# First chunk of x loaded ahead of the key weights, waves of ones moved, and the order string renewed

## The diff under test

The load of the first chunk of x is issued ahead of that of wk, and its statistics, scaling and turning come ahead of the turning of wk. The waves of ones at the start go from 30 to 27; after the second turning of chunk 0 there are 2 in place of 3; 3 new ones follow the second projection of chunk 0, and 3 the turning of the mini tile of queries. The wait for the identity matrix moves from the turning of weights to the first turning of x. The string `ORDER` is a new one, with differences from its first to its last line.

```diff
--- before.py
+++ after.py
@@ -78,9 +78,9 @@
 HSLOTS = 3
 MAX_SLOTS = 4
 FIRST_ON_DVE, FIRST_ON_ACT = (0, 1), (2, 3)
-WARM_WAVES = 30
-
-WAVES_AFTER = {("beta",): 1, ("xturn", 0, 1): 3}
+WARM_WAVES = 27
+
+WAVES_AFTER = {("beta",): 1, ("xturn", 0, 1): 2, ("project", 0, 1): 3, ("xturn_mini",): 3}
 
 
 PARTS_OF_KEYS = ["q"] + list(range(NT))
@@ -171,11 +171,11 @@
             return steps + [("band", which, n) for n in range(PARTS)]
         return steps + [("bands", which)]
 
-    loads = [("w_load", "wk"), ("x_load", 0), ("w_load", "wq"), ("xqp_load",), ("x_load", 1), ("w_load", "wv"), ("x_load", 2)]
+    loads = [("x_load", 0), ("w_load", "wk"), ("w_load", "wq"), ("xqp_load",), ("x_load", 1), ("w_load", "wv"), ("x_load", 2)]
     loads += [("rows_load",)] + [("x_load", j) for j in range(3, NT)]
-    keys = [("wstat", "wk"), ("stats", 0), ("rstd", 0), ("wscale", "wk"), ("first_scale",), ("wturn", "wk")] + normal(1)
+    keys = [("stats", 0), ("rstd", 0), ("wstat", "wk"), ("first_scale",), ("wscale", "wk")] + turned(0) + [("wturn", "wk")] + normal(1)
     for j in range(NT):
-        keys += turned(j) + (normal(j + 2) if j + 2 < NT else []) + projected(j)
+        keys += (turned(j) if j else []) + (normal(j + 2) if j + 2 < NT else []) + projected(j)
     queries = [("wstat", "wq"), ("beta",)] + normal("q") + [("wscale", "wq"), ("wturn", "wq")] + turned("q") + projected("q")
 
     values = [("wstat", "wv"), ("wscale", "wv"), ("wturn", "wv")]
@@ -210,13 +210,13 @@
 
 
 ORDER = (
-    "lklllkkqkqkllllqqkqqkkkkklvkkkkkkqqqqqkklvqqqkklkkkkkkvkllkkkmevkkkkkkvmkekkkkkkkkmekkkkkkvkmmekkkmk",
-    "kmkmeekkkkkkkmmmkmseksemvvsmmsmppsmvkvmsemvsesvmmmsmvvmvmempspevsevmmmmpsmppsmsmkkspsmmpmspppmsmpsmv",
-    "esvpmvmmvvmmvmmpmvvpvmvmmvvmmvvmvffmvmmevvfmmmmmvfvfsmsmmsfmspesmpsmmspmssvmsvpfsmspsmspsmspsmspsmsp",
-    "msspmssvmmmesmspmsepsmspsmsvmesvvesmppsmpsmmpssfpmsfmffpmsfmsmfsmfmsspmsmpfmsfmsespfesfmfsmespsmspsm",
-    "spsmspsmspsmsmspsespspmmsmpsmspmmspdsspmsspmmspmspmsspmspfsmspmfsdmdssdsffppsmmspsmfsdsfdspdpsspdsps",
-    "sdpspsmspdsfssmpspsdsmpdsspssmmmpmsspmspssmmpssdppmsmmspsmsffsmpmsfdsspmsdpmpmsmspssffsmpfsmspsdsppm",
-    "fmsspmfffsppfmfssffsfspfpssffffssppffpffsffffppfffffffffffff",
+    "lkllllkklqkklqqqqkqvlkkklkvlkkkkkqkqqqkqqkkqvvkkqkkklkkkkvklkkeekkkkvklekkmkkkkkkmmkkkkkkkmkmkkekkkk",
+    "mkmmemkkkkkkkemmmkseksemvvsmmsvmppmsmmvsevsesvmmmsmvvmvmppmesevmsemmpsmppmksspmsmvmksmpmsfppkmpsmsmv",
+    "mvsppmvmpmmmpvvmvmmvvvmvmmmvmvvvmvmmevveffmvmmmmvfvsmsmmsmpsffesmpsmmsmpssvmsfpsmspsmspsmspsmspsmspm",
+    "sspmssmvvmmmsmspmsmpsmspsesvmsmvvesmppsmpsmmpsspfmsfmffmpsfmsefsmfsmspesfmpmsfsmesffpsemmfsmspsfdsps",
+    "mspsmspsespsmsmspsmssmppmsmpsmspmmspmsspesfpsmspsmspsmmpsmpsmsmpsdsmddsfsfmppsdspsdfsmsfmspmpsspdsfs",
+    "dspsdpsssppmfspsdmspsdspsdsmpmsmspsmspsmspssmpsmpmdpmmspsfsmmfsmfpssdpssmpdmmmpsspssfdsfpsmspsfmpfpf",
+    "pfssmmffmssmfffspfssffsspppffffpfssfpsssffpfpffpffffffffffff",
 )
 
 
@@ -1072,7 +1072,6 @@
                 u = unit_of.get(step)
                 if kind == "wturn":
                     name = step[1]
-                    pe.wait_ge(eye_loaded, 16)
                     pe.wait_ge(w_scaled, NC * (number["wscale", name] + 1))
                     bank = own_bank(step)
                     for c in range(NC):
@@ -1089,7 +1088,9 @@
                     waves(WAVES_AFTER.get(step, 0))
                 elif kind == "xturn":
                     _, which, c = step
-                    if which != 0 and c == 0:
+                    if which == 0 and c == 0:
+                        pe.wait_ge(eye_loaded, 16)
+                    elif c == 0:
                         pe.wait_ge(scaled, number["scale", which] + 1)
                     bank = own_bank(step)
                     if which == "q":
@@ -1107,6 +1108,7 @@
                     for c in range(NC):
                         last = nc.tensor.transpose(bank[:, RS * c:RS * (c + 1)], xqp[0:RS, QT, P * c:P * (c + 1)], eye[0:RS, 0:RS])
                     last.then_inc(work_ready, 1)
+                    waves(WAVES_AFTER.get(step, 0))
                 elif kind == "project":
                     _, which, oc = step
                     name = "wq" if which == "q" else "wk"
```

## The program it belongs to

```python
def reference(x, wq, wk, wv, wo, W_r, W_k, W_v, mu_r, mu_k):   # x: 1 x 4096 x 256, 16 heads of 16
    h = layernorm(x)
    q, k, v = h @ wq.T, h @ wk.T, h @ wv.T
    scores = where(causal, heads(q) @ heads(k).T / 4, -10000)
    x = x + merge(softmax(scores) @ heads(v)) @ wo.T
    h = layernorm(x)
    h_prev = shift_by_one_token(h)
    xr, xk = mu_r * h + (1 - mu_r) * h_prev, mu_k * h + (1 - mu_k) * h_prev
    return x + sigmoid(xr @ W_r.T) * (square(relu(xk @ W_k.T)) @ W_v.T)
```

## Baseline

| | us |
|---|---|
| two executions | 320.25 and 343.73 (median 331.99) |
| profiled execution, its own time | 320.44 |
| its span, slowest core | 318.4 (cores 316.3 to 318.4) |
| TensorE matmul busy | 295.6 (93%) |
| VectorE busy | 246.1 (77%) |
| ScalarE busy | 214.6 (67%) |
| GpSimd busy | 72.7 (23%) |

### Profiler output for the unedited kernel

One profiled execution on the slowest core, in us unless ns is written; L12 is line 12 of the kernel. 1 busy time (PEld: TensorE's weight loads), 2 busy tenths in 40 slices (PEclk: granted clock), 3 DMA queues, 4 the chain that ended last, 5 costly groups with the idle time before them and its releaser, 6 DMA issues.

```text
span 318.4 us, 12204 instructions; the slowest of 8 cores (316.3 to 318.4 us)
## 1 busy us (share of the span) xinstructions
PE 295.6 (93%) x5208; PEld 177.6 (56%) x5208; DVE 246.1 (77%) x525; ACT 214.6 (67%) x309; POOL 72.7 (23%) x190
## 2 busy tenths in 40 slices
PE   8989999999989999999899999899999989889985
PEld 8655455466655564444565454444654457667773
DVE  5986999989999999975899977878866657453342
ACT  1354344466554226799878799878999988887823
POOL 5499888022211010002100021002100221120110
PEclk9999999999999999999999999999999999999999
DMA  7937934300042000000000100000000000000100
GB/s 189 302 130 249 317 129 172 147 12 35 5 138 83 2 2 5 0 2 5 4 2 2 34 3 2 4 2 2 6 2 3 2 4 8 21 4 11 27 18 16
DMA packets 9592, 16.72 MB, mean 53 GB/s; under 512 B 1572, under 2 KB 4628, under 8 KB 9508
## 3 DMA queue, kind: packets, MB, share of 16 engines
q1 hardware_dynamic: 9236, 15.80, 15.1%
q0 software_dynamic: 160, 0.08, 0.2%
q10 hardware_dynamic: 144, 0.07, 0.1%
HBM read 8.20 MB, written 0.53 MB: 27 GB/s over the span
## 4 chain that ended last, share of the span: by engine, by line
PE 62%; DVE 19%; ACT 7%; issue 7%; DMA 2%; POOL 2%; SPq 0%; POOLq 0%; DVEq 0%; ACTq 0%
PE ctx_ps L1221 18%; DVE row_max L929 16%; PE banks L1056 12%; PE banks L1158 10%; PE banks L1119 9%; PE banks L1139 6%; ACT probs L790 3%; PE banks L1265 3%; DMA early<-core_wq 2%; PE banks L1102 1%; PE banks L1284 1%; ACT shared L790 1%; PE banks L1171 1%; DVE shared L990 1%; POOL shared L677 1%
## 5 line engine op out<-in xcount | busy, mean ns | idle before, releaser
L929 DVE TENSOR_REDUCE row_max<-banks 128x1 f32<-128x512 f32 x288 | 179.4, 682 | 34.0 <-PE banks L1158 24.2
L790 ACT ACTIVATE probs<-banks,pow_out 128x1008 f32<-128x1008 f32 (+3 forms) x118 | 115.5, 1026 | 17.7 <-PE banks L1056 16.1
L1056 PE MATMUL banks<-queries,keys 64*64 64x126 f16 (+3 forms) x1856 | 62.2, 238 | 5.5 <-ACT probs L790 1.6
L1158 PE MATMUL banks<-keys,queries 64*64 64x512 f16 (+3 forms) x704 | 58.8, 357 | 5.8 <-DVE row_max L929 3.2
L1221 PE MATMUL ctx_ps<-probs,values 128*32 128x126 f32 (+3 forms) x1304 | 58.6, 308 | 1.4 <-issue 1.4
L1056 PEld LDWEIGHTS banks<-queries,keys 64*64 64x64 f16 x1856 | 34.7, 106 | 37.8 <-ACT probs L790 12.3
L790 ACT ACTIVATE shared<-banks,pow_out 128x1008 f32<-128x1008 f32 (+2 forms) x46 | 47.3, 1063 | 8.4 <-PE banks L1056 8.2
L1221 PEld LDWEIGHTS ctx_ps<-probs,values 128*32 128x32 f32 x1304 | 32.1, 109 | 17.5 <-issue 11.0
L1158 PEld LDWEIGHTS banks<-keys,queries 64*64 64x64 f16 x704 | 19.8, 104 | 31.3 <-DVE row_max L929 12.7
L1139 PE MATMUL banks<-wvT,shared 128*128 128x256 f32 x128 | 34.5, 398 | 0.3 <-DVE row_max L929 0.2
L714 POOL TENSOR_SCALAR_AFFINE_SELECT probs<-probs 62x126 f32<-62x126 f32 x44 | 12.8, 292 | 87.1 <-ACT probs L790 87.1
(11 more groups left out here) (129 smaller groups left out, 258.5 us busy)
## 6 DMA issues: line engine op xcount, KB each, us to landing
keys<-halves SPq DMA_DIRECT2D x24, 256.0 KB, 2.5
values<-core_x SPq DMA_DIRECT2D x8, 512.0 KB, 5.7
shared<-core_xqp SPq DMA_DIRECT2D x1, 640.0 KB, 9.6
queries<-ctx_sb SPq DMA_DIRECT2D x2, 288.0 KB, 2.6
shared<-core_xq SPq DMA_DIRECT2D x4, 126.0 KB
out<-shared SPq DMA_DIRECT2D x4, 126.0 KB
keys<-core_key_rows SPq DMA_DIRECT2D x12, 32.0 KB
queries<-core_query_rows SPq DMA_DIRECT2D x1, 288.0 KB, 11.4
```

The source lines that it names most:

```text
L790: nc.scalar.activation(probs(step[1:])[:, :, 0:w], banks[:, first:first + 2, 0:w], ACT.Exp, scale=pow_out[:, 5:6]).then_inc(probs_ready, 1)
L929: nc.vector.reduce_max(row_max[R, g][:, e, n, c:c + 1], bank, AXX).then_inc(max_done, 1)
L1056: last = nc.tensor.matmul(out[head_rows(half, 64), e, at:at + width_of(R) - first], keys_of(g, h, e, P * kb + 64 * half, 64), by_run(queri ...
L1158: last[e] = nc.tensor.matmul(out[e][head_rows(x, 64), at:at + w], queries_of(g, x, e, slice(RS * r, RS * (r + 1))), keys_of(g, x, e, T * c ...
```

## Expected

TensorE was taken as nearly saturated at full clock from about 20 us on. From 320.3 us, 0.2 us gained at the start and 0.5 us of spilled ones added gave about 320.6 us, range 317.0 to 324.0.

## Measured

New time over old: 1.0072, so slower.

| | before | changed |
|---|---|---|
| median of all executions | 320.71 us | 323.28 us |
| range | 319.18 to 350.89 us (35) | 321.63 to 352.15 us (36) |
| ratio, 95% interval | | 1.0072 [1.0052, 1.0092] |
| slowest core of the profiled execution | 318.4 us | 321.2 us |

What follows compares the result with a forecast made beforehand.

Steps and rivals of the forecast that it cites:

- The ones can win no clock on this core.: TensorE from about 20 us on: busy nearly without a gap at a granted clock of 1.00, so no clock gain.
- wq should still land then.: Start loads: with the same bytes ahead of it, wq should still land and release VectorE at 8.97 us.
- VectorE has the same work behind it: Start, after wq lands: VectorE's remaining work was claimed unchanged; no separate size given.
- A gain of 0 to 0.3 us: Start: the first projection, before at 13.58 us, was to begin at 13.3 to 13.6 us, gaining 0 to 0.3 us.
- 0.5 us of spilled ones: Turning and projecting the queries: six new waves overfill waits of 0.68 and 0.46 us, adding some 0.5 us to TensorE's path.
- Plus or minus 2 us, without a sign: New string's order of maxima, scores and sums: estimated at plus or minus 2 us, as TensorE and row maxima are near saturation.

## Looking back

### Why the prediction was wrong about the size: the clock of the late cores and the middle of the string

The forecast was 320.6 us, 0.3 us above the kernel before. The change made the kernel slower by 0.72% [0.52%, 0.92%], 2.3 us. The main cause is in two parts. With 27 waves of ones at the start in place of 30, some cores of the changed kernel drop to the half clock in the first 20 us: with 30 waves put back alone it took 1.0030 of the time before, for 1.0072, and the slowest core went from 321.2 to 319.4 us. And letters 130 to 391 of the new string cost 1.7 us on cores at full clock when they alone were changed (ratio 1.0035). With both undone, and all else of the change kept (the new start, that is the loads, the six added waves and the first 129 letters, up to about 55 us, and the last letters), the ratio was 0.9974 [0.9946, 1.0002].

- **"The ones can win no clock on this core."** That the core that was read had nothing to win was true; that fewer ones could lose the clock was not asked. In the profiled execution of the kernel before no core fell; TensorE's wait ahead of the beta product (a small product that needs the statistics of wk and wq) was at most 1.30 us. The change takes three waves away ahead of it. On core 6 of the changed kernel the wait was 1.71 us, and the clock was 0.50, the 1.2 GHz level, for 6.8 us from 13.1 us on: 3.4 us of work. This term wasn't in the sum at all. The Trainium skill, "TensorE: Matmul & The Clock Gate", section "Part 1: The HAM clock gate (the 'warmup' mystery)", puts it so: "the default state is throttled, and activity releases the throttle." The traces agree: on core 6 the levels seen are 1.00 and 0.50, and the fall came behind the idle stretch, with 0.39 of 2 us busy. That three waves fewer cost the clock is shown by kernels that differ in nothing else: 71 of 280 cores of the changed kernel were low with 27 waves and 2 of 96 with 30, and on one chip 24 of 96 of the kernel before with 27 and 9 of 272 with 30. That they do it through a longer wait is argued: in another kernel with the new start and 30 waves, three cores waited 1.77 to 1.84 us at the same place and kept their full clock.
- **The time is that of the slowest of eight cores.** All arguments were made on one core. In the changed kernel 71 of 280 cores were low, with a mean clock under 0.996, about two of eight in each execution, and the slowest core was one of them in 30 of 35 executions. The mean core at full clock took 318.0 us, the slowest core 321.2 us (median).
- **Fewer waves alone were no loss.** With 27 waves as the only edit of the kernel before, a quarter of the cores were low (24 of 96; of the two in the profiled execution one fell at the turning of the queries, not at the beta product) and the time didn't move (0.9991). There the low cores had a mean span of 317.4 us; with 27 waves, the new start and the old later letters they had 320.1 us. In the new start TensorE waits 0.77 us behind the turning of wk, inside the low stretch on the cores that were longest low, and 8 of 88 cores had a mean clock under 0.99, against 1 of 96. It is thus the shorter run of ones together with the new start that costs. Why some cores stay low twice as long isn't settled: core 2 of the changed kernel has the same wait, at the end of its low stretch, and was low for 3.4 us only.
- **"wq should still land then."** The bytes ahead of it are the same, but on core 6 wq released VectorE at 10.24 us, where 8.97 us had been read on core 7 of the kernel before. And on most cores wq is not what VectorE waits for. "VectorE has the same work behind it" overlooks that the statistics of wk, made before while VectorE waited for x, now stand between those of x and of wq. On core 0 x came at 6.66 us, a microsecond earlier than before, and wq's statistics still began at 9.80 us, for 9.55 us before. The beta product started at 9.2 to 11.6 us over the cores, for 10.1 to 10.9 us before: the late cores, which set the time, became later. The first projection, forecast for 13.3 to 13.6 us, started between 12.4 us on core 4 and 15.8 us on core 2.
- **"A gain of 0 to 0.3 us" from the start, and 0.5 us of spilled ones.** The forecast net cost of the start was 0.3 us. At full clock the kernels with the new start were 0.9 us longer, by two pairs with the later letters of before and the same number of waves (317.0 against 316.1 us with 27 waves, 318.7 against 317.8 us with 30). Where this comes from is open. The six new waves, and a new wait of 0.77 us ahead of the first projection since wk is turned last, would be the obvious cause, but the traces don't bear it out. From the beta product to the product with wv that follows the last projection of keys, TensorE of core 3 took 55.0 us before and 54.8 us changed:

```profile
10.32 0.35 PE L1087 MATMUL banks<-norms,probs 128*128 128x2 f32 x2 [0.52 <-DVE norms L871]
...
65.33 1.99 PE L1139 MATMUL banks<-wvT,shared 128*128 128x256 f32 x8
```

```profile
10.02 0.28 PE L1086 MATMUL banks<-norms,probs 128*128 128x2 f32 x2
...
64.85 1.99 PE L1142 MATMUL banks<-wvT,shared 128*128 128x256 f32 x8
```

Seven of eight cores took 54.8 to 55.2 us for this before, and cores 0, 3 and 5 of the changed kernel 54.8 to 54.9 us. So the spilled 0.5 us isn't seen either. Cores 1 and 7, early at the beta product, took 56.4 us and had lost their lead by then.

- **"Plus or minus 2 us, without a sign" for the string.** The sum put this term at nothing. The middle letters alone cost 1.7 us, and the last ones alone seem to give back 0.8 us (ratio 0.9974 [0.9944, 1.0005]). Between 82 and 117 us VectorE's 58 maxima had run without a pause in the kernel before; in the new order they pause for 1.01 us on core 0. This is where a saturated engine is starved. The same pause, 1.03 us, came with the middle letters alone. In that kernel core 0 fell 1.6 us behind between its 40th and its 100th maximum, 73 to 111 us, and lost nothing from there to the 220th, at 201 us; the pause is 1.0 of these 1.6 us. What holds TensorE for the 0.92 us ahead of it stays open; on cores 2 and 7 of the changed kernel there was no such pause.

The parts nearly add up on cores at full clock: 0.9 us (new start), less 0.9 us (three waves fewer), plus 1.7 us (middle), less 0.8 us (end), is 0.9 us; measured was 318.0 less 316.9, 1.1 us, though the chip of the first number is not on record and the kernel before differs by up to 0.9 us between chips. A part of the 0.9 us of fewer waves may be selection, as late cores drop out into the low ones. The slowest core pays the lost clock on top. The sum doesn't fit all kernels as well: the changed kernel with 30 waves should by this be 1.8 us longer at full clock, and was 1.1 us.

### What to carry to other kernels

Before filler work is taken away from the start of a kernel on many cores, read the wait behind it on every core, not on the profiled slowest one, and count over many executions the cores whose clock falls: the time is that of the worst core, and the wait of one execution doesn't tell whether the clock holds. Filler that looks useless, because the clock is 1.00 with it, may be why the clock is 1.00. When a long order of steps is renewed, cut old and new order at places where both have done the same steps, and time the stretches apart; here one stretch cost 1.7 us and another seems to have given back 0.8 us.

### What the runs showed of the hardware

- Five cores that stood idle for 1.58 to 2.28 us, after 8 us of ones, dropped to the half clock 0.4 to 1.6 us after the wait had ended, while they were busy again, and stayed there for 3.4 or 6.8 us. Four other cores with waits of 1.59 to 1.84 us in the same place stayed at full clock, so the length of the wait doesn't settle it.
- The same waves of ones don't end at the same time on all cores. Core 6 of the changed kernel ran 6 or 7 passes in each microsecond from 2 to 6 us and 11 from 7 us on, though the profile shows a clock of 1.00 for all of it; on core 2 of the kernel with the new start, 30 waves and the old later letters the 11 came from 5 us on. The 27 waves of the changed kernel ended at 9.3 to 10.3 us, the 30 of the kernel before at 9.6 to 10.8 us.
- Cores that run the same program get their first 512 KB at quite different times: the first x of the changed kernel released VectorE at 4.7 us on core 4 and at 6.7 us on core 0.
- On one chip there were drops to another level: a granted clock of 0.81, in the middle of dense work (TensorE busy for 2.00 of 2 us), for 3.5 to 9.1 us, and at nearly the same time on two neighbouring cores (with the middle letters new, cores 6 and 7 from 30.5 and 30.7 us on, cores 4 and 5 from 41.0 and 40.8 us on). On that chip 78 of 176 cores of the kernel before had a mean clock under 0.996; on the other two 9 of 272 and 8 of 136. The Trainium skill, "TensorE: Matmul & The Clock Gate", section "Part 1: The HAM clock gate (the 'warmup' mystery)", tells of such a third level, 13/16 (0.81), for a whole die; the level agrees. In the execution above pairs of cores took it at different times, and it ended while the work went on; in that of the changed kernel with 30 waves and the old middle letters all four cores of the die were at it from 34.8 to 39.8 us.
